# Layernorm's mean and variance made by two accumulating passes on ScalarE instead of VectorE's batch-norm instructions

**Profile.** The page is one execution under the profiler, slowest core; times in us unless marked ns, Lnnn a source line. Parts: engine busy times, 40 slices in busy tenths (PEclk is TensorE's granted clock), DMA queues, the critical chain, the costliest instruction groups (busy, mean ns, idle before and its releaser), DMA issues. The chain is left out here.

```text
span 1036.6 us, 22139 instructions
## 1 busy us (share of the span) xinstructions
PE 918.4 (89%) x7874; PEld 386.8 (37%) x7874; DVE 864.4 (83%) x1132; ACT 714.9 (69%) x1542; POOL 457.1 (44%) x588
## 2 busy tenths in 40 slices
PE   3888425999999999999999999999999799999988
PEld 1554311333433244244333433344433423333257
DVE  6999759899899987987788787978798689996786
ACT  3556200688788877886787687777787678889942
POOL 4677567365300335145634555253423155345510
PEclk9999755799999999999999999999999999999999
DMA  9767521300200334054412543154505222112113
GB/s 327 263 239 268 189 76 28 113 2 14 65 29 2 103 106 124 19 162 127 132 54 81 154 126 113 45 162 133 134 4 151 78 68 57 37 42 65 50 51 123
DMA packets 82278, 106.65 MB, mean 103 GB/s; under 512 B 10193, under 2 KB 59257, under 8 KB 81145
## 3 DMA queue, kind: packets, MB, share of 16 engines
q1 hardware_dynamic: 75640, 87.40, 26.5%
q0 software_dynamic: 6528, 17.83, 6.6%
HBM read 67.37 MB, written 37.50 MB: 101 GB/s over the span
## 5 line engine op out<-in xcount | busy, mean ns | idle before, releaser
L1266 DVE TENSOR_REDUCE blk<-psP 128x2 f32<-128x1024 f32 (+2 forms) x576 | 640.2, 1160 | 107.9 <-PE psP L1423 55.4
L1211 ACT ACTIVATE probs<-psS 128x512 f32<-128x512 f32 (+3 forms) x1280 | 588.5, 540 | 192.6 <-PE psS L1461 177.0
L1461 PE MATMUL psS<-Qs,Ks 50*128 50x512 f16 (+3 forms) x1280 | 321.3, 354 | 11.6 <-ACT probs L1211 8.7
L1420 PE MATMUL psP<-Ks,Qs 48*128 48x512 f16 (+3 forms) x1280 | 284.5, 365 | 44.1 <-DVE blk L1266 21.8
L1516 PE MATMUL psO<-probs,Vs 128*32 128x512 f32 (+3 forms) x2560 | 301.1, 545 | 5.9 <-POOL probs L1105 4.9
L1105 POOL TENSOR_SCALAR_AFFINE_SELECT probs<-probs 128x512 f32<-128x512 f32 x128 | 82.2, 642 | 353.0 <-ACT probs L1211 343.6
L1461 PEld LDWEIGHTS psS<-Qs,Ks 50*128 50x128 f16 x1280 | 92.5, 94 | 237.1 <-ACT probs L1211 147.3
L1420 PEld LDWEIGHTS psP<-Ks,Qs 48*128 48x128 f16 x1280 | 75.5, 95 | 160.0 <-DVE blk L1266 99.9
L1423 PE MATMUL psP<-later,eye 64*128 64x128 bf16 x1024 | 90.3, 223 | 0.0
L1516 PEld LDWEIGHTS psO<-probs,Vs 128*32 128x32 f32 x2560 | 51.8, 108 | 88.0 <-issue 67.8
L1128 POOL DMA_INDIRECT xn<-norm_scratch,ids x72 | 69.4, 964 | 20.7 <-issue 11.4
(11 more groups left out here) (171 smaller groups left out, 742.0 us busy)
## 6 DMA issues: line engine op xcount, KB each, us to landing
xn<-we_scratch SPq DMA_DIRECT2D x72, 256.0 KB
expert_scratch<-xn SPq DMA_DIRECT2D x36, 256.0 KB
v_scratch<-vst SPq DMA_DIRECT2D x8, 1024.0 KB, 4.0
qk_scratch<-part SPq DMA_DIRECT2D x32, 256.0 KB, 4.0
Vs<-v_scratch SPq DMA_DIRECT2D x16, 512.0 KB, 3.9
Ks<-qk_scratch SPq DMA_DIRECT2D x192, 32.0 KB
Qs<-qk_scratch SPq DMA_DIRECT2D x192, 32.0 KB
acc<-x SPq DMA_DIRECT2D x8, 512.0 KB, 9.1
```

The costliest lines, as they stand in the source:

```text
L1211: nc.scalar.activation(probs[u % NPR][:, h, q0:CH], psS[:, n % SB, q0:CH], ACT.Exp, scale=exp_scale).then_inc(s_read[n % SB], 1)
L1266: nc.vector.tensor_reduce(out, src, AX.X, ALU.max).then_inc(item_ok[slot], 1)
L1420: ins = pe.matmul(psP[:, slot, at:at + w], Qs[r][rows, qt // CT, p, t * P:(t + 1) * P], Ks[r][rows, kc, p, 0:w], start=True, stop=True)
L1461: pe.matmul(psS[:, n % SB, q0:CH], Ks[r][rows, kt // CT, p, kt % CT * P:(kt % CT + 1) * P], Qs[r][rows, c, p, q0:CH], start=True, stop=Tru ...
```

**Starting point.**

| what | us |
|---|---|
| time, median of 3 runs | 1046.91 (1044.14 to 1047.57) |
| the profiled execution, its own time | 1038.29 |
| the profiled execution, span of the trace | 1036.6 |
| busy in the span: PE / DVE / ACT / POOL | 918.4 / 864.4 / 714.9 / 457.1 |
| DVE `bn_stats`, 32 instructions | 11.2 |
| DVE `bn_aggr`, 32 instructions | 3.2 |
| ACT square roots of the variance, 8 instructions | 2.4 |

**Computes.**

```python
def _layernorm(x, axis=-1, eps=1e-05):
    m = jnp.mean(x, axis=axis, keepdims=True)
    v = jnp.var(x, axis=axis, keepdims=True)
    return (x - m) / jnp.sqrt(v + eps)
...
    x = L0_attn_X
    xn = _layernorm(x, axis=-1)
    x = x + _L0_attn_ref(xn, L0_attn_Wqkv, L0_attn_Wout, L0_attn_bout) + _L0_ffn_ref(xn, L0_ffn_gate_w, L0_ffn_gate_b, L0_ffn_expert_w, L0_ffn_expert_b)
```

**Modification.** VectorE's `bn_stats` and `bn_aggr` go. ScalarE reads each tile twice: once with Identity and an accumulator (the sum of the row), once with Square, the negated mean as bias and an accumulator (the sum of squared deviations). What these passes write besides the sums goes to a tile that nobody reads, and ScalarE waits for each of them before the next. VectorE turns the four sums into negated means with one small instruction between the two passes. The square root takes the sum of squares with the 1/256 folded into its scale.

```diff
+            def moments(s, j, b):
+                act.wait_ge(x_in[s], 16)
+                for t in range(CT):
+                    nc.scalar.activation(unused[:, :], acc[:, b * TT + j * CT + t, :], ACT.Identity,
+                                         accum_out=sums[b][:, t:t + 1]).then_inc(moved, 1)
+                    act.wait_ge(moved, ONE + 2 * CT * s + t + 1)
+
+            def spread(s, j, b):
                 act.wait_ge(stats, ONE + s + 1)
-
-                nc.scalar.activation(std[b][:, :], mv[b][:, :, 1], ACT.Sqrt, bias=eps[:, :], scale=XSCALE ** -2).then_inc(std_ok, 1)
+                for t in range(CT):
+                    nc.scalar.activation(unused[:, :], acc[:, b * TT + j * CT + t, :], ACT.Square, bias=mean[b][:, t:t + 1],
+                                         accum_out=squares[b][:, t:t + 1]).then_inc(moved, 1)
+                    act.wait_ge(moved, ONE + 2 * CT * s + CT + t + 1)
+
+                nc.scalar.activation(std[b][:, :], squares[b][:, :], ACT.Sqrt, bias=eps[:, :], scale=XSCALE ** -2 / D
+                                     ).then_inc(std_ok, 1)
...
-            deviation(0, 0)
+            moments(0, 0, 0)
+            spread(0, 0, 0)
             normal_x(0, 0, 0)
-            deviation(1, 1)
+            moments(1, 0, 1)
+            spread(1, 0, 1)
             act.wait_ge(w_step, ONE + WQ)
...
                         high_x(s + 1, 1 - b)
+                    if not last:
+                        moments(s + 2, j + 1, b)
                     high(s, 0)
                     if not last:
-                        deviation(s + 2, b)
+                        spread(s + 2, j + 1, b)
...
-                for t in range(CT):
-                    dve.sem_inc(carrier, 1)
-                    nc.vector.bn_stats(stat[:, t, :], tile_of(j, b, t)).then_inc(norm_step, 1)
-                for t in range(CT):
-                    dve.wait_ge(norm_step, ONE + base + t + 1)
-                    dve.sem_inc(carrier, 1)
-                    ins = nc.vector.bn_aggr(mv[b][:, t, :], stat[:, t, :])
-                ins.then_inc(stats, 1)
+            def norm_a(s, b):
+                dve.wait_ge(moved, ONE + 2 * CT * s + CT)
+                nc.vector.tensor_scalar_mul(mean[b][:, :], sums[b][:, :], -1.0 / D).then_inc(stats, 1)
```

More of the change, by code:

```diff
@@ L100, in project @@
         wscale = sb("wscale", [P, 4])
-        stat = sb("stat", [P, CT, 6])
-        mv = [sb(f"mv{i}", [P, CT, 2]) for i in range(2)]
+        sums = [sb(f"sums{i}", [P, CT]) for i in range(2)]
+        mean = [sb(f"mean{i}", [P, CT]) for i in range(2)]
+        squares = [sb(f"squares{i}", [P, CT]) for i in range(2)]
+        unused = sb("unused", [P, D])
         std = [sb(f"std{i}", [P, CT]) for i in range(2)]
@@ L145, in project @@
         stats = sem("stats")
+        moved = sem("moved")
         std_ok = sem("std_ok")
@@ L361, in _ @@
         def _(act):
-            def deviation(s, b):
-                act.wait_ge(stats, ONE + s + 1)
-                nc.scalar.activation(std[b][:, :], mv[b][:, :, 1], ACT.Sqrt, bias=eps[:, :], scale=XSCALE ** -2).then_inc(std_ok, 1)
+            def moments(s, j, b):
[5 more added lines that the diff above has]
+            def spread(s, j, b):
+                act.wait_ge(stats, ONE + s + 1)
+                for t in range(CT):
[4 more added lines that the diff above has]
+                                     ).then_inc(std_ok, 1)
             def high_x(s, b):
@@ L466, in norm_c @@
                 nc.vector.reciprocal(rstd[b][:, :], std[b][:, :]).then_inc(norm_step, 1)
-                dve.wait_ge(norm_step, ONE + (CT + 1) * (s + 1))
-                nc.vector.scalar_tensor_tensor(out=less[b][:, :], in0=mv[b][:, :, 0], scalar=-1.0, in1=rstd[b][:, :],
-                                               op0=ALU.mult, op1=ALU.mult).then_inc(less_ok, 1)
+                dve.wait_ge(norm_step, ONE + s + 1)
+                nc.vector.tensor_tensor(less[b][:, :], mean[b][:, :], rstd[b][:, :], ALU.mult).then_inc(less_ok, 1)
             def low_x(s, b):
@@ L544, in _ @@
             dve.wait_ge(const, ONE + 2)
-            dve.wait_ge(x_in[0], 16)
-            norm_a(0, 0, 0)
+            norm_a(0, 0)
             norm_c(0, 0)
@@ L549, in _ @@
             max_qkv()
-            dve.wait_ge(x_in[1], 16)
-            norm_a(1, 0, 1)
+            norm_a(1, 1)
             scale_qkv()
@@ L581, in body @@
                     if not last:
-                        dve.wait_ge(x_in[s + 2], 16)
-                        norm_a(s + 2, j + 1, b)
+                        norm_a(s + 2, b)
                     rope(s, j, 3)
```

**Outcome.** Slower: a run takes 2.1% more time than it did.

The changed kernel takes 1066.74 us (median of 10 runs, 1063.75 to 1071.29) against 1045.18 us (median of 10, 1039.78 to 1047.57) for the kernel before: ratio 1.0211, 95% interval 1.0187 to 1.0235, so 22 us slower. The profiled execution of the changed kernel has a span of 1061.9 us.

A forecast was written before the change was run, and what follows sets the result against it. VectorE bounds the loop before, ScalarE after the change: 13 us lost in six loop steps plus 6 us ahead of the loop, 19 us in all, for 1066 us, range 1057 to 1076.

The forecast's parts named there:

- The bound changes from VectorE to ScalarE: In the loop, ScalarE's step of 13.6 us exceeds VectorE's 9.45, so VectorE's savings are lost in waits for ScalarE.
- Each pass 0.70 us: ScalarE's eight new passes over 128x256 per loop step: 0.70 us each, none overlapping, 5.6 us a step.
- 0.3 us for the mean's trip to VectorE: In each loop step, the mean's trip to VectorE adds about 0.3 us to ScalarE's 12.65 us of work.
- 0.6 us of semaphore gaps: In each loop step, semaphore gaps add some 0.6 us to ScalarE's work, for a step of 13.6 us.
- The loop's 13 us: Six loop steps that make statistics each go from 11.4 to 13.6 us, 13 us in all, reaching the end.
- The first rope 6 us later: Ahead of the loop, sixteen passes are 11.2 us, partly filling ScalarE's idle time; first rope 6 us later, reaching the end.
- If a pass costs 0.4 us, VectorE stays the bound and the kernel gets faster: Rival: ScalarE's 10.25 us fit its idle time, VectorE saves 1.6 us in six steps, 1039 us; faster by over 0.3%: 0.04.

**Why the prediction was right, and where it was right by luck.**

**The main cause.** ScalarE waits between its two groups of passes for one instruction of VectorE, the multiplication of 128x4 row sums by -1/256. With that trip taken out and all passes left, by scaling the first pass so that its accumulator gives the negated mean, the kernel took 1052.08 us, ratio 1.0047, where the change has 1.0211: by the times about 17 of the 22 us are the trip's, and by the traces 14 of the 20 us that are lost until the routing's choices are written. A loop step fell from 13.45 to 11.55 us (11.41 before the change), and the first rotary multiplication came 2.8 us earlier. What is left lies mostly in the sixteen passes ahead of the loop, by the traces: with VectorE's batch-norm instructions put back there as well, these choices were written 1.21 us later than before the change instead of 6.16. The times show it less sharply, with ratios of 1.0047 (1.0028 to 1.0066) and 1.0027 (1.0012 to 1.0043).

**"The bound changes from VectorE to ScalarE": right.** ScalarE is busy for 11.4 of a step's 13.3 to 13.6 us, VectorE for about 10, where 9.45 was forecast. ScalarE had had 4.35 us idle in a step, and the passes took 4 x 0.54 + 4 x 0.64 = 4.7. So they filled that idle time almost exactly and left none to hide a wait in; without the trip they cost only 0.14 us a step. Before the change ScalarE waited 2.89 us per step for the statistics at no cost; after it, a shorter wait of 1.73 us was paid in full.

**"Each pass 0.70 us": mis-sized, too high.** Measured starts are 0.54 us apart without a bias tile and 0.64 with one. Eight come to 4.7 us, not 5.6. That each is delayed by the wait for the one before was right: without the waits inside each group they were 0.40 and 0.49 apart, and the kernel's ratio was 1.016. The price was taken from the pass that writes the normalized tiles, 597 ns, which has both a scale and a bias of one value per partition. The new ACTIVATE with the bias tile takes 508 ns, the one without 417. The Trainium skill, "ScalarE: Activation LUTs", section "What ACT_TABLE_LOAD costs", adds about 93 ns for each operand of one value per partition; the trace agrees, with 91 ns.

**"0.3 us for the mean's trip to VectorE": this is the step that failed.** It measured 1.73 us in the mean of six loop steps, and 2.67 and 0.30 us ahead of the loop. I had priced the instruction, and neither its place nor what can hold it up. Its place in VectorE's order is behind the third rotary multiplication and a split of the expert weights. That alone costs about 0.7 us: with a `tensor_reduce` in its place, which took 0.14 to 0.16 us all eight times, ScalarE still waited 0.70 to 0.75 us in five of six steps, and the kernel's ratio was 1.013. The rest comes from two things. In four of the six steps of the changed kernel the multiplication was held up until GpSimd's running instruction ended and took 0.88 to 1.12 us, against 0.15 to 0.17 us where GpSimd was idle; ahead of the loop it took 2.46 us, through a whole row of GpSimd's fills. In the other two steps it took 0.15 us, but the third rotary multiplication ahead of it had stood 0.66 and 1.07 us for TensorE, whose twelve products took 4.89 and 4.70 us there instead of 2.75, and ScalarE waited 1.9 us. The Trainium skill, "SBUF — State Buffer", section "Who interferes with whom", says that a `tensor_scalar` in a two-port mode and a GpSimd instruction exclude each other for a whole instruction, whoever issues first, and that a `tensor_reduce` on trn2 never contends. The trace agrees that the multiplication waits and the `tensor_reduce` does not, which took 0.15 us in the middle of a GpSimd instruction of 1.59 us; at the start the multiplication was held beyond one instruction, as it didn't get in between one fill and the next.

**"0.6 us of semaphore gaps": mis-sized.** The measured terms, 7.05 of old work, 4.7 of passes and 1.73 of trip, come to 13.48 us and already make up the step of 13.45, so nothing is left for gaps (those between the passes are within the 4.7). Without the trip ScalarE was idle for only 0.25 of 11.55 us. The step was forecast at 13.6 us and came to 13.45 because the errors cancel: passes 0.9 and gaps 0.6 too high, the trip 1.4 too low. The loop's 13 us against 12.9 (19.99 - 7.05) were therefore right in the sum and not in the terms. Had I believed these terms, I would have looked for the gain in shorter passes, where the cheapest gain is the trip.

**"The first rope 6 us later": near in size, in part by luck.** It was 7.05 us later. Without the trip, which the estimate left out here, it was 4.23 us later, so the trip is 2.8 of the 7.05 and the passes cost less than was thought. The table load did come early, at 4.59 us, but the square root then needs a second load of 1.28 us at 14.03, which I had not counted; the kernel before had one. With batch-norm instructions ahead of the loop alone the first rope was at 26.04 us instead of 32.76, the routing's choices were written 7.83 us earlier and the ratio was 1.0127: the delay reaches the end undiminished.

**"If a pass costs 0.4 us, VectorE stays the bound and the kernel gets faster": it did not happen.** Even with passes at 0.40 and 0.49 us a step took 12.95 us, since the trip then lasted longer, 2.07 us in the mean. The fastest form tried, with the passes only in the loop and no trip, has a step of 11.59 us with ScalarE as the bound, so VectorE's saving of some 1.3 us was not collected. A kernel with neither the trip nor the waits between the passes was not run; whether it would be faster than the kernel before is not shown.

**What to carry to other kernels.**

Here the work moved to ScalarE used up its idle time first, and after that a wait that it brought with it was paid in full, where a longer wait had been free before. So count the waits that moved work brings with it, each by the position of the instruction in the other engine's order and by what can hold it up there, and not by its length alone. Look, too, for an instruction that is there anyway and can do what the trip is made for: here it was the scale of the first pass. When a forecast sum comes out, its terms still need a look: here three of them were off and cancelled.

**What the runs showed of the hardware that was not expected.**

**Who starts first on VectorE and GpSimd decides a microsecond.** In the kernel with `tensor_reduce` the same pair of instructions, VectorE's split of the expert weights and GpSimd's sum of rotary terms, took 0.74 and 1.59 us when VectorE's started first, and 1.68 and 1.16 us when GpSimd's started 0.03 us ahead of it. In the changed kernel, a `reciprocal` of 128x4 numbers that ran in the middle of a GpSimd instruction took 0.18 us, the product of two small tiles right behind it 0.70, to the end of GpSimd's instruction:

```profile
95.42 1.26 POOL L343 TENSOR_TENSOR turn<-turn 128x512 f32<-128x512 f32 x1
...
95.80 0.18 DVE L474 RECIPROCAL rstd<-std 128x4 f32<-128x4 f32 x1 [1.77 <-ACT std L379]
96.01 0.70 DVE L476 TENSOR_TENSOR less<-mean,rstd 128x4 f32<-128x4 f32 x1
```

**TensorE's clock fell in some of the steps.** Before the change the granted clock was 1.00 in each of the loop's steps from 32.89 to 89.93 us. In the changed kernel TensorE waits for ScalarE's normalized tiles, and in some steps the granted clock is then at the lower of its two levels, 1.2 GHz instead of 2.4. Its timeline and the granted clock of the same stretches:

```profile
72.43 1.97 PE L690 MATMUL psT<-ident,xn 128*128 128x128 f32 x8 [3.80 <-ACT xn L402]
74.19 4.89 PE L698 MATMUL psQ<-xp,wqp 128*128 128x512 f16 x12
...
86.02 1.10 PE L690 MATMUL psT<-ident,xn 128*128 128x128 f32 x8 [1.59 <-ACT xn L402]
86.95 2.75 PE L698 MATMUL psQ<-xp,wqp 128*128 128x512 f16 x12
```

```profile
72.40:74.20 1.80, 1.77 (x9) 1.71 (x10) 0.73 (x2) 1.80 (x4) 0.62 (x1) 0.50 0.96 369
74.20:79.00 4.80, 4.80 (x14) 1.82 (x13) 4.14 (x5) 3.38 (x11) 4.59 (x4) 0.55 0.58 193
...
86.00:89.70 3.70, 3.68 (x22) 2.24 (x23) 2.64 (x4) 3.64 (x10) 2.53 (x2) 1.00 0.90 323
```

In these rows the first number behind GpSimd's busy time and count is the clock: 0.50 and 0.55 after an idle time of 3.80 us, 1.00 after one of 1.59. Twelve matmuls took 4.89 us in the one and 2.75 in the other. The step with the lower clock took 13.59 us and the next 13.33. What the clock costs is not separated by this: in the first the late products set VectorE's order back and the multiplication took 0.15 us, in the second it was held by GpSimd for 1.12 us. Without the trip the lower clock cost nothing: a step with a mean clock of 0.85 took 11.55 us and one with 1.00 took 11.56.
